# Scan layer: the second half of the next slot's transposes is issued ahead of the older tile's sum over states

## The diff under test

In each turn the wait for the reader of the lent bank and the second four transposes come ahead of the sum over states of tile t - 3, instead of behind it. In turns that lend no bank, the same reordering holds without a wait between.

```diff
                     read = use(b, k)
                     turn_v(t, 1)
-                    if t >= LAG:
-                        sum_y(t - LAG)
                     if read:
                         pe.wait_ge(*read)
                     turn_v(t, 0)
+                    if t >= LAG:
+                        sum_y(t - LAG)
                 for t in range(K * B - LAG, K * B):
                     sum_y(t)
```

## The program it belongs to

```python
xs = x * sel[:, None, :]                       # sel: one gate per sequence and channel
delta = softplus(xs @ delta_W.T + delta_b + dt_bias)
Bm, Cm = xs @ B_W.T + B_b, xs @ C_W.T + C_b
A_d = exp(A * delta[..., None])                # A = -exp(A_log), 16 states
B_d = (A_d - 1.0) / A * Bm[:, :, None, :]
def step(h, inputs):
    Ad_t, Bd_t, x_t, C_t = inputs
    h = Ad_t * h + Bd_t * x_t[..., None]
    return h, einsum('bdn,bn->bd', h, C_t)
```

## The kernel as it stood

| | |
|---|---|
| median of 3 runs | 4124.31 us (4122.96 to 4128.16) |
| profiled execution, its own time | 4127.02 us |
| its span | 4125.2 us |
| PE busy | 3236.5 us (78%) |
| DVE busy | 2025.3 us (49%) |
| ACT busy | 1597.0 us (39%) |
| POOL busy | 1400.2 us (34%) |
| from 700 to 729 us (29 us) | PE 24.83, DVE 28.50, ACT 24.27, POOL 19.97 us busy, granted clock 1.00 |
| from 729 to 803 us (74 us) | PE 58.77, DVE 54.22, ACT 53.18, POOL 59.65 us busy, granted clock 0.88 |

### Profiler output for the unedited kernel

How to read it: one execution, slowest core, us unless ns; L and a number is a source line. 1 busy time by engine, 2 the same in 40 slices (tenths; PEclk the granted TensorE clock), 3 DMA queues, 4 the chain that set the end, 5 groups by cost and what they waited for, 6 DMA issues and landing times. The chain is left out here.

```text
span 4125.2 us, 54746 instructions
## 1 busy us (share of the span) xinstructions
PE 3236.5 (78%) x17260; PEld 2340.5 (57%) x17332; DVE 2025.3 (49%) x3589; ACT 1597.0 (39%) x3079; POOL 1400.2 (34%) x1125
## 2 busy tenths in 40 slices
PE   0677887878755899997069989998998866999990
PEld 0344444444435788886046655655565565888880
DVE  2688898888876000001645555555555551000005
ACT  0777877778731111111233433333333321111112
POOL 0687778777735000001612311321321341000006
PEclk9899999999985899998579999999999958999995
DMA  5111121112121021211200000000000021211105
GB/s 189 57 62 62 62 73 62 62 61 68 68 68 78 37 85 50 88 46 41 66 19 2 1 2 2 2 1 2 1 2 1 14 91 46 92 46 65 72 25 163
DMA packets 90956, 209.69 MB, mean 51 GB/s; under 512 B 12752, under 2 KB 57584, under 8 KB 86608
## 3 DMA queue, kind: packets, MB, share of 16 engines
q1 hardware_dynamic: 78416, 173.12, 11.8%
q0 software_dynamic: 12288, 33.57, 2.4%
HBM read 149.37 MB, written 57.28 MB: 50 GB/s over the span
## 5 line engine op out<-in xcount | busy, mean ns | idle before, releaser
L648 POOL TENSOR_TENSOR ssm_hc<-ssm_hh,ssm_crep 128x1024 f32<-128x1024 f32 x256 | 605.9, 2368 | 239.1 <-DVE ssm_hh L758 185.6
L758 DVE TENSOR_TENSOR_SCAN ssm_hh<-ssm_Ad,ssm_slot 128x1024 f32<-128x1024 f32 x256 | 585.2, 2286 | 35.8 <-POOL ssm_hc L648 14.7
L412 PE MATMUL ssm_yps<-ssm_hc,ssm_diag 128*128 128x512 f32 x1024 | 509.6, 622 | 26.0 <-POOL ssm_hc L648 25.7
L402 PEld LDWEIGHTS ssm_slot<-g_ident,ssm_vT 128*128 128x128 f32 x2048 | 255.4, 148 | 342.7 <-issue 168.3
L402 PE MATMUL ssm_slot<-g_ident,ssm_vT 128*128 128x128 f32 x2048 | 326.2, 288 | 149.8 <-DVE ssm_hh L758 70.4
L535 ACT ACTIVATE ssm_vT<-ssm_xn,ssm_BT 128x256 f32<-128x256 f32 x1024 | 433.5, 496 | 1.2 <-PE ssm_slot L402 1.2
L1722 POOL TENSOR_TENSOR gla_th<-gla_qT,gla_hmask 128x512 f32<-128x512 f32 x128 | 139.2, 1103 | 752.1 <-DVE gla_kpad L1843 632.5
L752 DVE SCALAR_TENSOR_TENSOR ssm_slot<-ssm_Ad,ssm_slot 128x1024 f32<-128x1024 f32 x256 | 310.7, 1214 | 153.9 <-PE ssm_slot L402 153.9
L526 ACT ACTIVATE ssm_Ad<-ssm_delta,ssm_negA 128x1024 f32<-128x1024 f32 x256 | 293.5, 1146 | 142.9 <-DVE ssm_hh L758 134.1
L1141 POOL DMA_INDIRECT f1c_got<-eout,f1c_at x64 | 81.3, 1271 | 627.6 <-DVE f1c_at L1160 601.5
L1079 ACT ACTIVATE f1e_h<-f1e_psH 128x512 f32<-128x512 f32 x160 | 95.6, 597 | 501.8 <-PE f1e_psH L1047 501.8
(11 more groups left out here) (342 smaller groups left out, 5490.5 us busy)
## 6 DMA issues: line engine op xcount, KB each, us to landing
ssm_crep<-ssm_crows SPq DMA_DIRECT2D x128, 512.0 KB, 3.5
f1w<-in_W SPq DMA_DIRECT2D x16, 1024.0 KB, 7.4
f2w<-in_W SPq DMA_DIRECT2D x16, 1024.0 KB, 7.3
slots<-zero SPq DMA_DIRECT2D x27, 384.0 KB, 5.7
f1e_rows<-slots SPq DMA_DIRECT2D x8, 1280.0 KB, 9.9
eout<-f1e_out SPq DMA_DIRECT2D x8, 1280.0 KB, 12.3
f2e_rows<-slots SPq DMA_DIRECT2D x8, 1280.0 KB, 9.9
eout<-f2e_out SPq DMA_DIRECT2D x8, 1280.0 KB, 12.3
```

The source lines that it names most:

```text
L402: last = nc.tensor.transpose(slot[t % 2][:, q * P:(q + 1) * P], vT[N % 2][:, q, c * P:(c + 1) * P], g.ident[:, :])
L412: last = nc.tensor.matmul(yps[:, c, h * HALF:(h + 1) * HALF], diag[:, k, :], hc[t % 2][:, h * HALF:(h + 1) * HALF], start=(n == 0), stop=( ...
L648: p_.tensor_tensor(hc[t % 2][:, :], hh[t % 2][:, :], crep[N % 3][:, :], ALU.mult).then_inc(s_hc, 1)
L758: v.tensor_tensor_scan(hh[t % 2][:, :], Ad[t % 3][:, :], slot[t % 2][:, :], 0.0, ALU.mult, ALU.add).then_inc(s_h, 1)
```

## Timing with the edit

The edit cost 2.2% of the run time.

The changed kernel takes 4214.41 us (4212.6 to 4216.5) against 4124.35 us before: a ratio of 1.0217, 95% interval 1.0199 to 1.0235, or 90 us more. The profiled execution's span is 4212.3 us, against 4125.2 us.

What follows compares the result with a forecast made beforehand. VectorE was taken to set the scan layer's pace, waiting on TensorE. Step-matrix turns 49 us plus output turns 11 us gave +60, shaded to +56: 4180 us, 8 times in 10 between 4143 and 4215 us.

Steps and rivals of the forecast that it cites:

- the main path, from the late sum to GpSimd: Scan layer, lent-bank turns: the sum behind the reader's wait is late, and GpSimd needs it to free a product buffer.
- The pace is VectorE's: Scan layer, 256 tiles: drive 1.2 us and scan 2.3 us per tile, 153.9 us idle before the drive for TensorE.
- The late sum holds GpSimd: In the stretch shown, the sum ends at 762.0 instead of 753.55, so GpSimd's product starts 6 us later, twice per batch.
- The gain in the other direction: Slot full up to 0.65 us earlier where the reader is already done; could save 18 us over 28 step-matrix turns.
- The output turns: TensorE, held for the 0.68 us addition before its sum, brings the next addition 0.4 us late, 28 times: 11 us.
- The term that was too small: Delays in the turns lending a bank for the step matrix: 7 us net in each of 7 batches, 49 us.
- The step-matrix stage: Late products twice per batch, smaller delays in the two turns before: 7 us net in 7 batches, 49 us.
- part of each delay would be won back: Part of the 6 us product delay returns, as the following sum is then waited for less; included in 7 us net.
- ScalarE's wait for GpSimd before its read: Scan layer: ScalarE's next read waits for GpSimd, and VectorE for both; no separate size given.
- The low clock: The sum after the read and transposes runs at the low clock that follows 3.91 us idle, taking 3.54 us.

## Afterwards

### Why the prediction was right, and which term was too small

The change makes the kernel slower, 4214.41 against 4124.35 us, because in the turns that lend a bank to the next batch's step matrix the older tile's sum now stands behind TensorE's wait for ScalarE's read of that bank. GpSimd needs that sum to free a product buffer, so it comes late with its product and with the softplus pieces queued behind it, and ScalarE, TensorE and VectorE wait for those in turn. (k is the number of a tile in its batch of 32, and the distance at k is the time from the start of scan k to that of scan k+1. The step-matrix turns are k = 18, 20, 22 and 24 of seven batches.) With the new order in these 28 turns alone the kernel lost 72 of the 90 us; with the new order everywhere else it lost 17 us. The forecast was 4180 us, between 4143 and 4215 us. The direction and the main path, from the late sum to GpSimd, were right. The loss is 1.6 times the 56 us forecast, and the time lies only 0.6 us inside the range, so that it is inside is luck: one term was too small, and two of the smaller steps went another way.

**The pace is VectorE's, and its wait for TensorE is what the order sets.** The prediction took the loss to show as idle time before the drive. It did: 153.9 us before, 223.9 us after, with the drive (the product with the decay) and the scan themselves unchanged.

**The late sum holds GpSimd.** It was forecast that in the turn k = 22 the product would start about 6 us late, since the sum would follow the read, the transposes and run at the low clock. In the trace after, GpSimd is idle 5.25 us there for the sum, where it went on at once before, and 5.82 us in the turn k = 24. (The forecast took the old sum to be what let the product begin at 756.01 us. That sum had ended at 753.55, and GpSimd came from its softplus piece, so about 2.5 us of slack were there; counted from 756.01 the delay comes out the same.) Its waits for sums rise from 48.9 to 255.6 us. That this hold is a cause and not a by-product is shown by giving four products per batch a place that no late sum holds: 44 us came back after the change, and only 10 us in the kernel before it. Not all of GpSimd's wait is loss, though: with the new order only outside the step-matrix turns it waited 168.9 us and the kernel lost just 17 us. There it is mostly its wait for VectorE's scan (168.9 to 69.8 us) that has changed its name.

**The gain in the other direction was real and small.** The slot is filled earlier where the reader is done early: the distance between scans at k = 16, ahead of the B and C turn, fell from 4.08 to 3.51 us. At k = 29, where no bank is lent and the sum itself waited 1.17 us for GpSimd with the transposes behind it, it fell from 4.44 to 3.51. At the step-matrix turns, for which the forecast named up to 18 us, there was no gain: all four distances ahead of their scans (k = 17, 19, 21 and 23) grew. The forecast said that such gains would remain if GpSimd had slack; between k = 18 and 26 softplus pieces stand between its products, and it had too little.

**The output turns.** The forecast was 11 us: TensorE, held for VectorE's 0.68 us addition before its sum, would overrun the period and bring the next addition 0.4 us late, 28 times. Measured 9.8 us, by another way: 0.28 us at each of k = 5, 7 and 9, and 0.81 us at k = 3, in six batches. The last batch has output turns and no input turns; it lost nothing there, though TensorE waited 0.62 us for its additions. What brings the addition late is the input turn ahead of the output turn (k = 4, 6, 8, 10). Before, the sum ran while ScalarE read the transposed input of the next batch:

```profile
682.66 1.88 PE L412 MATMUL ssm_yps<-ssm_hc,ssm_diag 128*128 128x512 f32 x4
...
684.38 0.60 PE L402 MATMUL ssm_slot<-g_ident,ssm_vT 128*128 128x128 f32 x4
...
685.24 0.66 PE L368 MATMUL ssm_slot<-g_ident,ssm_ysb 128*128 128x128 f32 x4 [0.26 <-DVE ssm_hh L758]
```

After, TensorE waits for that read, the sum stands behind it, and the output's transposes (L368) behind the sum, so that VectorE waits for them:

```profile
737.41 0.66 PE L402 MATMUL ssm_slot<-g_ident,ssm_vT 128*128 128x128 f32 x4 [1.35 <-ACT ssm_xnT L470]
...
737.90 1.88 PE L412 MATMUL ssm_yps<-ssm_hc,ssm_diag 128*128 128x512 f32 x4
...
739.62 0.60 PE L368 MATMUL ssm_slot<-g_ident,ssm_ysb 128*128 128x128 f32 x4
...
740.26 0.69 DVE L735 TENSOR_TENSOR g_xres<-g_xres,ssm_slot 128x512 f32<-128x512 f32 x1 [0.71 <-PE ssm_slot L368]
```

The addition starts 3.32 us after scan 3 before (686.22 against 682.90) and 4.13 us after it in the kernel after (740.26 against 736.13), which is the 0.81 us. The size was right by luck, as the step behind it was wrong: it is the same sum behind a reader's wait as in the step-matrix turns.

**The term that was too small.** The step-matrix stage was set at 7 us net in each of seven batches, 49 us. With the new order in its turns alone it was 72 us, about 10 us a batch. The prediction said that part of each delay would be won back, as the next sum would be waited for less. At k = 25 the opposite happened: 3.52 us between scans before, 8.56 after, which makes 35 us over seven batches. GpSimd, late for the second time, frees the buffer of the softplus logarithm late; ScalarE stands 7.28 us in front of that logarithm with the next tile's weighted input queued behind it, and TensorE and VectorE wait for that input. ScalarE's wait before the logarithm rose from 47.0 to 137.3 us in all. With the four products in places of their own it fell to 35.9 us, and k = 25 to 3.51. The prediction named ScalarE's wait for GpSimd before its read, and not the one before its logarithm: the wait before the read fell, from 30.8 to 19.4 us. The Trainium skill states in PSUM — Partial Sum Buffer, section Engine vs sequencer instructions, that the queues of ScalarE, VectorE and GpSimd are strict FIFO and that matmuls start and complete in program order; the trace agrees, as the sum whose input was ready waited 7.77 us behind the transposes, and `vT` 7.28 us behind the logarithm.

**The low clock.** The forecast put the late sum at 3.54 us. The clock does fall behind the idle time: TensorE's granted clock in two stretches of the kernel after, before and behind the read of k = 22,

```profile
656.00:668.00 12.00, 4.80 (x21) 2.59 (x19) 5.47 (x3) 5.05 (x9) 10.26 (x8) 0.85 0.14 44
668.00:673.00 5.00, 4.43 (x17) 2.87 (x18) 3.10 (x2) 2.74 (x6) 0.58 (x1) 0.67 0.00 2
```

(the third number from the end is the clock's share of 2.4 GHz, 0.85 and then 0.67, so that part of the second stretch ran at 1.2 GHz). The sum took 2.79 us in this turn and 3.35 us in the next of the step-matrix turns instead of 1.88. The Trainium skill describes the same pattern in TensorE: Matmul & The Clock Gate, section HAM oscillation: a short burst of matmuls behind a wait for DMA starts throttled, every time round. Here the wait is for ScalarE, and the trace agrees: the two sums took 2.79 to 2.93 and 3.35 to 3.42 us in all seven batches.

With TensorE kept busy through that wait the sum took 1.88 us, and the kernel 4189.51 us, 25 us less than after the change and still 63 us more than before it. So the low clock in these two turns is not what makes up most of the loss. It is not shown that the 25 us are its share of the loss: the kernel before has sums at the low clock too, of 3.3 to 3.6 us in the turns right behind these two in most batches, and was not run with TensorE kept busy. All sums together took 509.6 us before, 523.3 us after and 507.8 us with TensorE kept busy.

**What stays open.** The products of even k were not given places of their own, so how much of the remaining 46 us over the kernel before is their hold, how much the clock, and how much the B and C turns was not separated; some 20 us of it lie in the stretch of the output and input turns, of which 10 are the cost of that edit itself. The splits are coarse for another reason too. Most inner batches settle on lengths that lie about 3.4 us apart: 133.1 us before, 136.5 with the new order only outside the step-matrix turns, 139.9 with the four products in places of their own after the change, 143.4 both with the new order in the step-matrix turns alone and with TensorE kept busy, 146.8 after the change. Over seven batches one such step is 24 us, as much as some of the differences above. Why the lengths come in steps was not followed. The 7 us that the later layers give back in the profiled executions were not followed either.

### What to carry to other kernels

On an engine that works its queue in order, a wait is free only if what stands behind it is needed no sooner than what the wait is for. In this kernel, work whose inputs are ready and whose end frees a buffer for another engine was better in front of the wait, although it delays the engine's own next step by its length; the same is worth trying first elsewhere. To judge such a move, follow the freed buffer: who writes it next, what that engine has queued behind it, and whether that comes back to the bottleneck.

### What the runs showed of the hardware that was not expected

TensorE's clock also fell after short idle times, and the same idle times did not lower it in another kernel. In the run with four products in places of their own, after the change, TensorE waited only 1.35 us for the read of the input turn k = 4, after 0.70 us of idle time in each of the turns before. The sum that followed took 3.18 us instead of 1.88 (3.0 to 3.2 us in all six batches that have such a turn), and the granted clock of the stretch was 0.62:

```profile
704.00:706.50 2.50, 1.09 (x8) 0.85 (x8) 2.40 (x3) 2.50 (x8) 2.38 (x2) 1.00 0.53 202
706.50:711.00 4.50, 4.46 (x14) 2.63 (x15) 2.29 (x2) 4.22 (x9) 1.30 (x3) 0.62 0.00 0
```

In the kernel after, the same turn comes after the same idle times, 0.70 us in each turn and then 1.35 us (the line of 737.41 above), and its sum took 1.88 us in all batches. So these idle times alone do not decide it; what else does was not found.
